# Finished keys kept in SBUF, five shared PSUM places and another order of scores and maxima in an eight-core attention and expert kernel

## The chip, the cores and the metric

The kernel runs on the 8 cores of one Trainium2 chip. The metric is the device time of the slowest core in microseconds (us), less being better. The cores don't talk to each other: each computes 256 of the 2048 rows of the result and reads all it needs itself.

## What is computed

x is one sequence of 2048 rows of 128 values. After a layer norm it goes through an attention layer with 16 heads of 64 and, beside it, through a layer of 8 experts with top-2 routing; both are added to x.

```python
def reference(x, w_qkv, w_fproj, b_fproj, w_out, b_out, w_router, w_gate, w_down):
    xn = layernorm(x)
    # attention: 16 heads of 64
    q, k, v = heads(xn @ w_qkv.T)
    fenc = fourier @ w_fproj.T + b_fproj          # sines and cosines of the position: "waves"
    q = q * cos + rotate_half(q) * sin + fenc
    k = k * cos + rotate_half(k) * sin + fenc
    a = softmax(q @ k.T * 64 ** -0.5) @ v
    attn = a @ w_out.T + b_out
    # experts: top 2 of 8, with a capacity per expert
    gates = softmax(xn @ w_router.T)
    hidden = silu(xn @ w_gate.T)
    ffn = sum(combine[:, e] * (hidden @ w_down[e].T) for e in range(8))
    return x + attn + ffn
```

## The kernel before

**Tiling.** The heads are taken two at a time, in 8 pairs: one head lies in the upper 64 partitions, the other in the lower 64. A core's 256 query rows stand against all 2048 keys. A *turn* is 256 keys (two blocks of 128) of one pair; a pair has 8 turns, so there are 64 turns, and b = 8 * pair is the first turn of a pair. Places in a pair are given below as "turn 0" to "turn 7" of eight. Keys are made in four chunks c of 512.

**Products.** Values that must be exact are held as a high part in a reduced fp32 format and the rest as a low part (`kh`/`kl`, `qh`/`ql`, `wh`/`wl`, `xh`/`xl`), and a product takes three matmuls.

**Order.** Every engine walks through one list, EVENTS, and does its own part of each event. The list is written by `make_plan` from tables of numbers: an event with the number -9 stands in the turn b - 9, that is nine turns ahead of its pair. Within a turn come the part `rows`, then `cols`, then `full`. Engines wait for each other by semaphores only, and each takes its instructions strictly in the order of the list.

**Events that the change or the prediction touches:**

- `S` t: the 16 score products of turn t (L383, helper `mm`, called from `scores`) into `scores_at`, which exists once, so that PE waits for the ACT exponential of the turn before (L601, `exps`). The POOL engine adds the exponentials up for the denominators (`add_up`, L301); in the last pair DVE does.
- `O` t: exponentials times values (`values`, into `oT`), both turns of an even and odd pair together in the even turn.
- `kk`, `kf`, `kl`: a chunk of the next pair's keys. `kk`: three products into one of two PSUM banks `k_bank`, DVE multiplies by the sines into `k_sin` (L823), which a DMA from SP's queue puts in turned order into `k_turn`, and by the cosines in place (L824). `kf`: PE adds the waves' part with one more product (helper `waves`), DVE adds `k_turn` (L831), ACT takes the high part `kh` (L666). `kl`: DVE takes the low part (L837).
- `mx`: products of high parts alone for an upper estimate of each row's largest score, two matmuls (one a head) whose rows DVE reduces (L848). `mq`: the negative maxima (`mneg`) are turned by PE into `mq`, which the scores take in.
- `qp`, `qs`, `ql`: the pair's queries, and their steps on DVE, POOL, ACT and POOL. `v`: two blocks of values for two pairs. `wh`, `wl`, `wn`: high part (ACT), low part (POOL) and load of the weights.
- `fold`, `den`: the two halves of the sums are added (POOL), PE sums them over the partitions, DVE inverts them (L880). `oc`: ACT copies `oT` (L698). `pj`: the output projection of a head (L892 adds it up).
- `lg`: router logits, 12 products of 8 columns for four blocks. `lt`, `rank`, `ct`, `hd`, `ex`: softmax, ranking, places, hidden layer and experts, in the last pair's turns (`EXPERT_AT`).

`mx`, `qp`, `v`, `lg`, `mq`, `den`, `pj`, `hd`, `ct`, `ex` and some events of the start share a *ring* of three PSUM banks in the order of the list; before it writes to a place, PE waits until the event that had it has been read. The start (layer norm, the first pair's keys and maxima) is written out by hand in START.

## Time and profile before

| | |
|---|---|
| median of 3 runs | 314.27 us (313.27 to 315.62) |
| the profiled execution | 314.43 us |
| its slowest core, first to last instruction (core 1) | 312.6 us, mean granted clock 0.956 |
| all cores | 307.5 to 312.6 us |
| busy: PE / DVE / POOL / ACT | 281.4 / 205.6 / 157.9 / 129.7 us |
| chain that ended last | PE 71%, DVE 9%, ACT 6%, DMA 4%, POOL 3% |

All views are of core 1. "Idle" in brackets behind a row of the timeline is the engine's time without work ahead of that row, with what ended it. PE is the engine of the products; on it matmuls overlap, so the start of the next row tells more than a row's length. A clock of 1.00 is 2.4 GHz, 0.50 is 1.2 GHz.

### The profile page before, as it was taken

The page shows a single profiled execution, that of the slowest core. Times are in us where ns is not written, and L with a number is a line of the kernel's source. Part 1 is how long each engine was busy: PE and PEld are TensorE (multiplying, and loading weights), DVE is VectorE, ACT ScalarE, POOL GpSimd, SP SyncE. Part 2 cuts the span into 40 slices and gives each one's busy share as a digit, 9 for nine tenths or more (in the row PEclk, how much of TensorE's full clock was granted, in tenths as well). Part 3 has the DMA queues.
Part 4 walks back from the last instruction along what each step waited for, and adds up shares of the span by engine and source line. Part 5 has one row for each costly group of instructions (what it writes and reads, how often), then busy time and mean ns, then how long its engine had stood idle before and what let it go on. Part 6 is the DMA issues. An engine that isn't in the chain of part 4 may idle for free.

```text
span 312.6 us, 6403 instructions; the slowest of 8 cores (307.5 to 312.6 us)
## 1 busy us (share of the span) xinstructions
PE 281.4 (90%) x2494; PEld 209.2 (67%) x2494; DVE 205.6 (66%) x421; ACT 129.7 (41%) x202; POOL 157.9 (50%) x101
## 2 busy tenths in 40 slices
PE   7577987799898999999999999999999999997994
PEld 7454555567676767776777677767676777864653
DVE  1854655667667886788678677766876676067582
ACT  1457342325353444354534553364435334231211
POOL 0242202356747685778568856885697657400000
PEclk9978999699999999999999999999999999697899
DMA  6992002501224121112111311131111110000000
GB/s 119 300 283 107 0 1 61 142 17 36 59 60 156 34 63 35 36 34 61 34 36 36 77 32 30 43 77 31 30 45 34 35 29 8 2 0 2 0 2 18
DMA packets 10573, 17.21 MB, mean 55 GB/s; under 512 B 2630, under 2 KB 4264, under 8 KB 10288
## 3 DMA queue, kind: packets, MB, share of 16 engines
q1 hardware_dynamic: 10544, 16.81, 20.5%
q8 instruction: 20, 0.33, 0.5%
q14 instruction: 9, 0.07, 0.1%
HBM read 9.33 MB, written 0.13 MB: 30 GB/s over the span
## 4 chain that ended last, share of the span: by engine, by line
PE 71%; DVE 9%; ACT 6%; DMA 4%; POOL 3%; issue 3%; SPq 1%; DVEq 0%; ACTq 0%
PE ring L383 22%; PE scores_at L383 21%; PE oT L383 17%; PE k_bank L383 11%; DMA probs<-in_x 3%; DVE mparts L848 3%; POOL sums L301 2%; ACT probs L601 2%; DVE acc L892 1%; ACT v L689 1%; ACT probs L639 1%; DMA k_turn<-k_sin 1%; SPq L314 1%; DVE cos L751 1%; DVE k_bank L831 1%
## 5 line engine op out<-in xcount | busy, mean ns | idle before, releaser
L301 POOL TENSOR_TENSOR sums<-sums,probs 128x1024 f32<-128x1024 f32 x42 | 100.2, 2387 | 37.8 <-ACT probs L601 37.1
L848 DVE TENSOR_REDUCE mparts<-ring 128x1 f32<-128x512 f32 x128 | 82.4, 685 | 52.4 <-PE ring L383 51.1
L601 ACT ACTIVATE probs<-scores_at 128x1024 f32<-128x1024 f32 x64 | 65.8, 1027 | 77.5 <-PE scores_at L383 75.5
L383 PE MATMUL oT<-probs,v 128*64 128x256 f32 x512 | 64.1, 393 | 0.0
L383 PEld LDWEIGHTS oT<-probs,v 128*64 128x64 f32 x512 | 34.6, 140 | 22.0 <-issue 8.1
L383 PE MATMUL scores_at<-qh,kh 64*128 64x256 f32 x256 | 43.5, 337 | 3.5 <-ACT probs L601 3.5
L383 PEld LDWEIGHTS scores_at<-qh,kh 64*128 64x128 f32 x256 | 24.8, 190 | 18.4 <-issue 9.9
L383 PE MATMUL ring<-kh,qh 64*128 64x512 f32 x128 | 28.4, 438 | 9.6 <-DVE acc L892 4.0
L383 PE MATMUL scores_at<-ql,kh 64*128 64x256 f32 x256 | 36.8, 284 | 0.0
L383 PE MATMUL scores_at<-mq,share 64*128 64x256 f32 x256 | 36.8, 284 | 0.0
L383 PE MATMUL scores_at<-qh,kl 64*128 64x256 f32 x256 | 36.7, 283 | 0.0
L666 ACT CAST kh<-k_bank 128x512 fp32r<-128x512 f32 x32 | 18.8, 587 | 40.7 <-DVE k_bank L831 38.2
L301 POOL TENSOR_TENSOR sums<-probs 128x1024 f32<-128x1024 f32 x7 | 16.7, 2385 | 21.4 <-ACT probs L601 21.4
L383 PEld LDWEIGHTS scores_at<-ql,kh 64*128 64x128 f32 x256 | 25.2, 193 | 0.1
L383 PEld LDWEIGHTS scores_at<-qh,kl 64*128 64x128 f32 x256 | 25.0, 192 | 0.0
L383 PEld LDWEIGHTS scores_at<-mq,share 64*128 64x128 f32 x256 | 25.0, 191 | 0.0
L831 DVE TENSOR_TENSOR k_bank<-k_bank,k_turn 128x512 f32<-128x512 f32 x28 | 19.4, 692 | 7.3 <-DMA k_turn<-k_sin 4.7
L383 PEld LDWEIGHTS ring<-kh,qh 64*128 64x128 f32 x128 | 12.5, 185 | 17.1 <-issue 6.2
L824 DVE TENSOR_TENSOR k_bank<-k_bank,cos 128x512 f32<-128x512 f32 x32 | 22.0, 689 | 0.8 <-PE k_bank L383 0.8
L689 ACT COPY v<-ring 128x512 f32<-128x512 f32 x32 | 18.6, 588 | 8.9 <-PE ring L383 8.8
L921 POOL TENSOR_TENSOR wl<-w_raw,wh 128x384 fp32r<-128x384 f32 (+1 forms) x8 | 8.6, 1070 | 22.0 <-ACT wh L628 22.0
L383 PE MATMUL ring<-wvh,xh 128*128 128x256 f32 x64 | 19.5, 305 | 0.0
(136 smaller groups left out, 453.3 us busy)
## 6 DMA issues: line engine op xcount, KB each, us to landing
k_turn<-k_sin SPq DMA_DIRECT2D x112, 64.0 KB, 2.1
w_raw<-in_w SPq DMA_DIRECT2D x6, 192.0 KB, 2.6
probs<-in_x SPq DMA_DIRECT2D x4, 256.0 KB, 7.1
cos<-in_cos SPq DMA_DIRECT2D x4, 256.0 KB, 7.6
sin<-in_sin SPq DMA_DIRECT2D x4, 256.0 KB, 9.1
swapped<-in_swapped SPq DMA_DIRECT2D x1, 1024.0 KB, 12.7
wd<-in_wd SPq DMA_DIRECT2D x1, 1024.0 KB, 5.3
probs<-in_four SPq DMA_DIRECT2D x4, 196.0 KB
```

The source lines that it names most:

```text
L301: eng.tensor_tensor(to, to if n > 1 else old, new, ALU.add).then_inc(summed, 1)
L314: sp.dma_start(dst, src).then_inc(s, 16)
L383: return pe.matmul(o, l, r, start=start, stop=stop, skip_group_check=True)
L601: act.activation(probs[:, t % SLOTS, :, :, :].rearrange("p a b c -> p (a b c)"), scores_at[:, :, :].rearrange("p a b -> p (a b)"), ACT.Exp ...
L639: ins = act.activation(x[:, b, :], x[:, b, :], ACT.Identity, scale=stats[:, 2, b:b + 1], bias=stats[:, 3, b:b + 1])
L666: act.copy(kh[p % 2][:, CHUNK * c:CHUNK * (c + 1)], k_banks[n % 2][:, :]).then_inc(k_high_done, 1)
L689: act.copy(v[g % 2][:, V_BLOCKS * s:V_BLOCKS * (s + 1), :], to[:, :]).then_inc(emptied["act"], 1)
L751: ins = dve.tensor_tensor(beats[:, :, e, some], gates[:, :, some], this, op)
L824: dve.tensor_tensor(k, k, cos[:, at], ALU.mult).then_inc(k_roped, 1)
L831: dve.tensor_tensor(k, k, k_turns[n % 2][:, :], ALU.add).then_inc(k_summed, 1)
L848: dve.tensor_reduce(mparts[:, OWN_BLOCKS * h + i_q, c:c + 1], to[:, :], AX.X, ALU.max).then_inc(emptied["dve"], 1)
L921: pool.tensor_tensor(wl[p % 2][:, some], w_raw[:, some], wh[p % 2][:, some].bitcast(F32), ALU.subtract).then_inc(wl_done, 1)
```

## The change

**Keys** of pairs 1 to 7 no longer stay in PSUM. The new event `kp` makes the three products in a shared place; DVE writes the sine part to `k_sin` and the cosine part to one of three SBUF buffers `k_cos`; the place is free after that. The waves' part comes from a table `fenc` of all 2048 positions, made once (`fe`, four chunks), which POOL adds (`kw`). `ka`: DVE adds `k_turn`, ACT takes `kh`; both of DVE's inputs now lie in SBUF, as do those of `kl`. PE's product with the waves is gone for these pairs.

**Places.** The two `k_bank`s join the ring once the first pair's keys are done: five places.

**Heads side by side.** `pj` issues the matmuls of both heads in turns. `mq` takes two full matmuls from a widened copy of the maxima, which ACT makes (new event `me`).

**Order.** `mx` stands ahead of `S` in every turn, `kh`'s cast (`ACT`) in the turn just before the first `mx` that reads it, and `qh` and `ql` are events of their own, a turn or two after `qs`. `fold` and, from the third pair on, `wl` go from POOL to DVE; the last pair's sums go to POOL but for one.

**Router.** Its 8 columns are appended to the last group's value weights (264 columns a block, one block a place); `lg` is gone. `wd` is loaded into the space of `swapped`. At the end, the last exponentials' share of the denominators stands behind the last `O`.

```diff
-KEYS_AT, FIRST_KEYS_AT = (-11, -9, -7, -5), (-9, -8, -7, -5)
-MAX_AT = ((-8, 0, 0), (-7, 0, 1), (-6, 1, 0), (-5, 1, 1), (-4, 2, 0), (-3, 2, 1), (-2, 3, 0), (-1, 3, 1))
+KEYS_AT, FIRST_KEYS_AT = (-13, -11, -9, -7), (-9, -8, -7, -6)
+WAVES_AT, FIRST_WAVES_AT = (-12, -10, -8, -6), (-8, -7, -6, -5)
+TURNED_AT, FIRST_TURNED_AT = (-10, -8, -6, -4), (-7, -6, -4, -3)
+MAX_AT = ((-9, 0, 0), (-8, 0, 1), (-7, 1, 0), (-6, 1, 1), (-5, 2, 0), (-4, 2, 1), (-3, 3, 0), (-2, 3, 1))
...
+        rows.get(t, []).sort(key=lambda ev: ev[0] not in ("kl", "kw", "mx"))
...
+def make_places():
+
+    slot, before, free = {}, {}, [(n, None) for n in range(RING_SLOTS)]
+    for ev in EVENTS:
+        if ev in (("kn", 0, CHUNKS - 2), ("kn", 0, CHUNKS - 1)):
+            free.append((RING_SLOTS + ev[2] % 2, ev))
+        elif in_ring(ev):
+            slot[ev], before[ev] = free.pop(0)
+            free.append((slot[ev], ev))
+    return slot, before
...
 @block.tensor
+                elif kind == "kp":
+                    _, p, c = ev
+                    w, at = slice(P * K, P * (K + 1)), slice(CHUNK * c, CHUNK * (c + 1))
+                    if c == 0:
+                        pe.wait_ge(wl_done, p + 1)
+                    last = three(to[:, :], wh[p % 2][:, w], wl[p % 2][:, w], xh[:, at], xl[:, at])
...
                     for i in range(OWN_BLOCKS):
-                        last = mm(to[:, D * i:D * (i + 1)], o_raw[ROWS[h], P * i:P * (i + 1)], wo[ROWS[h], p, :])
+                        for h in range(2):
+                            last = mm(slot(("pj", p, h))[:, D * i:D * (i + 1)], o_raw[ROWS[h], P * i:P * (i + 1)], wo[ROWS[h], p, :])
...
 @block.scalar
+                elif kind == "ka":
+                    _, p, c = ev
+                    n = CHUNKS * (p - 1) + c
+                    act.wait_ge(k_summed, n + 1)
+                    if p >= 2:
+                        act.wait_ge(scores_done, TURNS * (p - 2) + 2 * c + 2)
+                    act.copy(kh[p % 2][:, CHUNK * c:CHUNK * (c + 1)], k_coss[n % COSS][:, :]).then_inc(k_high_done, 1)
...
 @block.vector
+                elif kind == "kp":
...
+                    dve.tensor_tensor(k_sins[n % 2][:, :], to[:, :], swapped[:, at], ALU.mult).then_inc(k_sined, 1)
...
+                    dve.tensor_tensor(k_coss[n % COSS][:, :], to[:, :], cos[:, at], ALU.mult).then_inc(emptied["dve"], 1)
+                elif kind == "ka":
...
+                    k = k_coss[n % COSS][:, :]
+                    dve.wait_ge(k_fenced, n + 1)
+                    dve.wait_ge(turn_here[n % 2], 64 * (n // 2 + 1))
+                    dve.tensor_tensor(k, k, k_turns[n % 2][:, :], ALU.add).then_inc(k_summed, 1)
...
 @block.gpsimd
+                elif kind == "kw":
...
+                    k = k_coss[n % COSS][:, :]
...
+                    wait_read(pool, ("kp", p, c))
+                    pool.tensor_tensor(k, k, fenc[:, CHUNK * c:CHUNK * (c + 1)], ALU.add).then_inc(k_fenced, 1)
```

**DVE in turn 2 of a pair** (turn 26 of the 64). `mparts` are the maxima, `inverse` is the read of the denominators. Before:

```order
L848 TENSOR_REDUCE mparts<-ring1 128x1 [waits ring_filled]
L848 TENSOR_REDUCE mparts<-ring2 128x1 [waits ring_filled]
L880 RECIPROCAL inverse<-ring0 128x4 [waits ring_filled]
L837 TENSOR_TENSOR kl0<-k_bank1,kh0 128x512 [waits k_high_done,ring_read_dve]
L892 SCALAR_TENSOR_TENSOR acc<-ring1,inverse,acc 128x128 [waits ring_filled]
```

And now:

```order
L922 TENSOR_REDUCE mparts<-ring1 128x1 [waits ring_filled]
L922 TENSOR_REDUCE mparts<-k_bank0 128x1 [waits ring_filled]
L954 RECIPROCAL inverse<-ring2 128x4 [waits ring_filled]
L347 TENSOR_TENSOR wl1<-w_raw,wh1 128x384 [waits wh_done,ring_read_dve]
L904 TENSOR_TENSOR k_cos2<-k_cos2,k_turn0 128x512 [waits turn_here0,k_fenced]
L910 TENSOR_TENSOR kl0<-k_cos2,kh0 128x512 [waits k_high_done]
```

The low weights and the sum that finishes a chunk of keys now stand behind the read of the denominators.

**PE at the end of the same turn**; `ones,sums` are the denominators. Before:

```order
L383 MATMUL oT<-probs,v1 64x256 x3
L383 MATMUL ring0<-ones,sums 64x1 [waits folded,ring_read_act]
L383 MATMUL ring0<-ones,sums 64x1 x7
L383 MATMUL scores_at<-qh0,kh1 128x256 [waits exp_done]
L383 MATMUL scores_at<-qh0,kh1 128x256
```

And now:

```order
L430 MATMUL oT<-probs,v1 64x256 x3
L430 MATMUL ring2<-ones,sums 64x1 [waits folded,ring_read_dve]
L430 MATMUL ring2<-ones,sums 64x1 x7
L430 MATMUL k_bank1<-kh0,qh1 128x512 [waits k_high_done,ring_read_dve,ring_read_act]
L430 MATMUL ring0<-kh0,qh1 128x512 [waits ring_read_act]
L430 MATMUL scores_at<-qh0,kh1 128x256 [waits exp_done]
```

PE's next work after the denominators was the scores; it is now the maxima's products of a chunk whose `kh` is made in this turn.

**ACT in turn 0**, where the pair before is finished (`o_raw`). Before:

```order
L601 ACTIVATE probs<-scores_at 128x1024 [waits summed,values_done,scores_done]
L698 COPY o_raw<-oT 128x256 [waits ring_filled,values_done]
L601 ACTIVATE probs<-scores_at 128x1024 [waits summed,values_done,scores_done]
L666 CAST kh0<-k_bank1 128x512 [waits scores_done,k_summed]
L689 COPY v0<-ring0 128x512 [waits ring_filled]
```

And now:

```order
L656 ACTIVATE probs<-scores_at 128x1024 [waits summed,values_done,scores_done]
L764 COPY o_raw<-oT 128x256 [waits ring_filled,values_done]
L720 CAST kh0<-k_cos1 128x512 [waits scores_done,k_summed]
L656 ACTIVATE probs<-scores_at 128x1024 [waits summed,values_done,scores_done]
```

The cast to `kh` has moved from behind the next turn's exponential to just behind the copy of `oT`.

## Rows read from the trace of the kernel before

**Rows 1.** Timeline of ACT (start, length in us): exponentials of turns 0, 8, 48, 56, 63

```profile
52.48 1.02 ACT L601 ACTIVATE probs<-scores_at 128x1024 f32<-128x1024 f32 x1
...
89.27 1.02 ACT L601 ACTIVATE probs<-scores_at 128x1024 f32<-128x1024 f32 x1 [0.57 <-PE scores_at L383]
...
240.01 1.03 ACT L601 ACTIVATE probs<-scores_at 128x1024 f32<-128x1024 f32 x1 [0.57 <-PE scores_at L383]
...
272.27 1.02 ACT L601 ACTIVATE probs<-scores_at 128x1024 f32<-128x1024 f32 x1 [1.83 <-PE scores_at L383]
...
304.51 1.03 ACT L601 ACTIVATE probs<-scores_at 128x1024 f32<-128x1024 f32 x1 [1.99 <-DVE sums L301]
```

**Rows 2.** Timeline of PE, turns 26 and 27: denominators, scores, projection, maxima, waves, keys

```profile
158.10 0.58 PE L383 MATMUL ring<-ones,sums 128*64 128x1 f32 x16
...
158.61 0.39 PE L383 MATMUL scores_at<-qh,kh 64*128 64x256 f32 x2
...
159.67 0.71 PE L383 MATMUL ring<-wo,o_raw 64*128 64x128 f32 x8
...
160.97 0.50 PE L383 MATMUL ring<-kh,qh 64*128 64x512 f32 x2 [0.59 <-DVE acc L892]
...
161.40 0.50 PE L383 MATMUL k_bank<-four,wf 98*128 98x512 f32 x1
...
161.74 0.40 PE L383 MATMUL k_bank<-xh,wh 128*128 128x512 f32 x1
```

**Rows 3.** Timeline of DVE in the same turns

```profile
158.73 0.18 DVE L880 RECIPROCAL inverse<-ring 128x4 f32<-128x4 f32 x1 [1.02 <-PE ring L383]
...
158.95 0.69 DVE L837 TENSOR_TENSOR kl<-k_bank,kh 128x512 fp32r<-128x512 f32 x1
...
160.31 1.25 DVE L892 SCALAR_TENSOR_TENSOR acc<-ring,inverse,acc 128x128 f32<-128x128 f32 x4 [0.67 <-PE ring L383]
```

**Rows 4.** Timeline of ACT: copy of oT, cast of kh, cast of qh

```profile
151.87 0.37 ACT L698 COPY o_raw<-oT 128x256 f32<-128x256 f32 x1 [1.08 <-PE oT L383]
...
155.16 0.59 ACT L666 CAST kh<-k_bank 128x512 fp32r<-128x512 f32 x1 [1.12 <-DVE k_bank L831]
...
172.85 0.41 ACT L679 CAST qh<-q_sum 128x256 fp32r<-128x256 f32 x1 [2.18 <-POOL q_sum L934]
```

**Rows 5.** Timeline of PE: values, the scores behind them, scores that waited

```profile
149.87 1.95 PE L383 MATMUL oT<-probs,v 128*64 128x256 f32 x16
...
151.75 0.39 PE L383 MATMUL scores_at<-qh,kh 64*128 64x256 f32 x2
...
174.72 0.39 PE L383 MATMUL scores_at<-qh,kh 64*128 64x256 f32 x2 [0.33 <-ACT probs L601]
```

**Rows 6.** Groups by line (busy us, mean ns, idle before): POOL's sums and folds

```profile
L301 POOL TENSOR_TENSOR sums<-sums,probs 128x1024 f32<-128x1024 f32 x42 | 100.2, 2387 | 37.8 <-ACT probs L601 37.1
...
L307 POOL TENSOR_TENSOR sums<-sums 128x512 f32<-128x512 f32 x7 | 8.9, 1275 | 0.5
```

**Rows 7.** Busy time and granted clock (PEclk) of six stretches of core 1

```profile
25.90:29.30 3.40, 1.79 (x8) 1.03 (x7) 1.29 (x2) 3.37 (x6) 0.00 (x0) 0.99 0.05 22
29.30:32.70 3.40, 3.40 (x14) 2.78 (x13) 1.39 (x2) 0.98 (x3) 2.38 (x1) 0.50 0.02 5
80.50:83.90 3.40, 2.20 (x18) 1.25 (x18) 1.67 (x3) 2.30 (x4) 1.71 (x3) 1.00 0.50 117
264.80:268.20 3.40, 2.68 (x32) 2.33 (x28) 0.91 (x3) 1.58 (x3) 2.17 (x2) 1.00 0.02 5
268.20:275.00 6.80, 6.80 (x40) 5.39 (x42) 0.58 (x2) 1.21 (x2) 1.72 (x2) 0.50 0.00 0
285.20:292.00 6.80, 6.07 (x23) 3.25 (x24) 4.34 (x16) 0.18 (x1) 0.00 (x0) 0.50 0.00 0
```

The columns are the stretch, its length, and busy time and instructions of PE, PEld, DVE, ACT and POOL, then PEclk, DMA share and GB/s.

**Rows 8.** Groups by line: one of the router's three kinds of product

```profile
L383 PE MATMUL ring<-wr_low,xh 128*128 128x8 f32 x16 | 4.3, 272 | 0.0
```

**Rows 9.** Timeline of PE in the start: maxima behind DVE's reductions

```profile
44.11 0.50 PE L383 MATMUL ring<-kh,qh 64*128 64x512 f32 x2 [0.48 <-DVE mparts L848]
```

More of the change, by code:

```diff
@@ L107, in make_plan @@
         b = TURNS * p
+        first = p == 1
         for c in range(CHUNKS):
-            at(full, b + (WAVES_AT, FIRST_WAVES_AT)[p == 1][c], "kf", p, c)
-            at(full, b + (LEFT_AT, FIRST_LEFT_AT)[p == 1][c], "kl", p, c)
+            at(rows, b + (LEFT_AT, FIRST_LEFT_AT)[first][c], "kl", p, c)
+            at(rows, b + (WAVES_AT, FIRST_WAVES_AT)[first][c], "kw", p, c)
     for t in range(ALL):
@@ L115, in make_plan @@
         b = TURNS * p
-        last = p == PAIRS - 1
+        first, last = p == 1, p == PAIRS - 1
         at(cols, b + TURNS, "oc", p)
-        at(cols, b + TURNS - last, "fold", p)
-        at(cols, b + (TURNS if last else DEN_AT), "den", p)
-        at(full, b + WEIGHTS_AT, "wh", p)
-        at(full, b + WEIGHTS_AT, "wl", p)
+        if last:
+            at(full, ALL - 1, "fold", p)
+            at(cols, ALL, "dn")
+            at(cols, ALL, "den", p)
+        else:
+            at(full, b + FOLD_AT, "fold", p)
+            at(cols, b + DEN_AT, "den", p)
         if p >= 2:
-            at(full, b + NEXT_WEIGHTS_AT - TURNS if p > 2 else 0, "wn", p)
-        for s, c, i in FIRST_MAX_AT if p == 1 else MAX_AT:
+            at(full, max(b + NEXT_WEIGHTS_AT, 0), "wn", p)
+            at(rows, b + WEIGHTS_AT, "wh", p)
+            at(cols, b + WEIGHTS_AT, "wl", p)
+        for s, c, i in FIRST_MAX_AT if first else MAX_AT:
             for ev in mx_events(p, c, i):
@@ L148, in make_plan @@
         assert t >= 0
-        if t % TURNS == TURNS - 1 and t < ALL:
-            rows[t] = sorted(rows[t], key=lambda ev: ev[0] != "mx")
+        rows.get(t, []).sort(key=lambda ev: ev[0] not in ("kl", "kw", "mx"))
         plan[t] = rows.get(t, []) + cols.get(t, []) + full.get(t, [])
@@ L438, in waves, with folded_sums @@
                 return mm(to, wf[0:FROWS, :], four[0:FROWS, at], start=False, stop=False)
+            def folded_sums(p, to, stop):
+                pe.wait_ge(folded, p + 1)
+                for i_q in range(OWN_BLOCKS):
+                    for h in range(2):
+                        last = halves(to[:, 2 * i_q + h:2 * i_q + h + 1], sums[:, p % 2, h, 0, P * i_q:P * (i_q + 1)], ones[:, 0:1],
+                                      start=(i_q == 0 and h == 0), stop=stop)
+                return last
             def fill(ev):
@@ L489, in fill @@
                         wait_read(pe, ("xt", s // 2))
-                    w = slice(GROUP * P * g, GROUP * P * (g + 1))
-                    for j in range(V_BLOCKS):
-                        b = V_BLOCKS * s + j
+                    wide = GROUP * P + (EXPERTS if g == LAST_GROUP else 0)
+                    w = slice(GROUP * P * g, GROUP * P * g + wide)
+                    for j in range(V_BLOCKS[g]):
+                        b = V_BLOCKS[g] * s + j
                         at = slice(P * b, P * (b + 1))
-                        last = three(to[:, GROUP * P * j:GROUP * P * (j + 1)], xh[:, at], xl[:, at], wvh[:, w], wvl[:, w])
+                        last = three(to[:, wide * j:wide * (j + 1)], xh[:, at], xl[:, at], wvh[:, w], wvl[:, w])
                 elif kind == "mx":
@@ L527, in fill @@
                     p = ev[1]
-                    pe.wait_ge(folded, p + 1)
-                    final = p == PAIRS - 1
-                    for i_q in range(OWN_BLOCKS):
-                        for h in range(2):
-                            last = halves(to[:, 2 * i_q + h:2 * i_q + h + 1], sums[:, p % 2, h, 0, P * i_q:P * (i_q + 1)], ones[:, 0:1],
-                                          start=(i_q == 0 and h == 0), stop=not final)
-                    if final:
-                        pe.wait_ge(exp_done, ALL)
+                    if p < PAIRS - 1:
+                        last = folded_sums(p, to, True)
+                    else:
                         for j in range(TURN):
@@ L995 @@
     }
-    order = ["x", "w", "wv", "wf", "wo", "bo", "wr", "wg", "wd", "cos", "sin", "swapped", "four", "ident", "tri", "earlier"]
+    order = ["x", "w", "wv", "wf", "wo", "bo", "wg", "wd", "cos", "sin", "swapped", "four", "ident", "tri", "earlier"]
     feeds = []
```

280 lines of the change are left out of this document (149 added, 131 removed).

## The prediction

> **What bounds the kernel now.** I read the clocks of the cores first (0.948 to 0.969, spans within 5 us: no core is odd), then the chain that ended last. PE holds 71% of it, and its busy share is 90%. The exponentials give the calendar [rows 1]: turn 0 at 52.48, turn 8 at 89.27, turn 48 at 240.01, turn 56 at 272.27, turn 63 at 304.51, end at 312.6. So the start takes 52 us, the first pair 36.8, the five pairs from turn 8 to 48 30.15 each, the seventh 32.3, and the last with the end 40.3.
>
> In the five steady pairs PE has work nearly always; there the reader should look only for the places where it waits. There are two kinds. In turn 6 POOL is late with the queries, ACT waits 2.18 for them in order, its exponential comes late and PE waits 0.33, with the maxima ahead of it late too [rows 4, 5]: 0.5 in all. In turn 3 PE waits 0.59 for a place that DVE has yet to read [rows 2]. Outside the steady pairs the clock counts: PE ran at 1.2 GHz from 29.3 to 32.7, from 268.2 to 275.0 and from 285.2 to 292.0 [rows 7].
>
> **What the change takes off PE, per steady pair.** The product with the waves: from its start to the next one 0.34 [rows 2], of which some 0.1 is the change of operands that the key products then pay themselves, so 4 x 0.25 = 1.0. The wait of turn 6: `qh` stands a turn behind `qs`, 0.5. The projection: the wait of 0.59, since five places are cycled instead of three, and its eight instructions in 0.71 become pairs that can run side by side (0 to 0.35; I take 0.2), so 0.8. `mq`: eight half-wide instructions become four full ones, nothing. Together 2.3. POOL loses the fold (1.28) and the low weights and gains four additions of 512 columns (1.28 each [rows 6]); with seven sums of 2.39 and three small steps it comes to under 26 of 33, so POOL alone binds nothing. DVE gets the fold and the low weights, some 1.2 a pair, which its share of 66% leaves room for. Its key instructions change their operands from PSUM to SBUF; no row shows that form beside a working POOL. From 0.1 less to nothing more each would be what the row of `kl` (0.69) and idle-POOL forms suggest; the other bound is below, as a rival.
>
> **What it puts on PE's path.** The maxima's products of a chunk are now the first thing in an odd turn, and their `kh` is cast at the end of the even turn ahead. PE takes its work in order, so whatever delays that cast stops everything. Four places a pair:
>
> - Turn 2 to 3. PE is through with the denominators 0.51 after they start, at 158.61 in the row; DVE starts the reciprocal at 158.73 and its next instruction at 158.95 [rows 2, 3]. Now come the low weights (384 columns, about 0.5 by the 512 columns of `kl`, 0.69), the key sum (0.69), then ACT's cast (0.59 [rows 4]) and a hop of 0.05. PE waits until 0.34 + 0.5 + 0.69 + 0.59 + 0.1 = 2.2 after the denominators. Bounds 2.0 and 2.5.
> - Turn 0 to 1. PE is through with the values at 151.75 [rows 5]; ACT copies `oT` from 151.87 for 0.37 [rows 4] and only then casts `kh`, 0.59: PE waits 1.1.
> - Turn 6 to 7. The two new widening copies stand ahead of the cast. The scores take PE 1.05 (158.61 to 159.67 [rows 2]) and the exponential 1.02 [rows 1], so ACT is free some 2.2 after they begin; copies and cast add 0.9 to 1.1. PE has the values beside that, 1.88 [rows 5], and is through at 2.9: 0.4.
> - Turn 4 to 5. DVE comes loaded from turn 3 (maxima, projection, a chunk, queries): 0.2.
>
> Together 3.9 (3.4 to 4.5). Before, the scores stood in each of these places, and they waited for nothing of the keys.
>
> **The clock.** A wait of 2.2 right behind products of one column is larger than what preceded the fall at 29.3: there PE had been idle 1.61 of the 3.4 us ahead [rows 7]. With 1.2 us idle, from 80.5 to 83.9, the clock stayed. So I expect one fall in each steady pair. The slow stretches in the rows last 3.4 or 6.8 us, and dense work in them takes double: 1.7 to 3.4 lost. I take 1.9, nearest to the row of 29.3, where dense work followed as it does here. Zero stays the lower bound.
>
> The Trainium skill (TensorE: Matmul & The Clock Gate, Why this matters for your kernels) advises to avoid idle gaps over about 3 us, and by that alone 2.2 would cost no clock and a steady pair would take 31.8. The row before 29.3 speaks against it, since 1.61 did.
>
> A steady pair then takes 30.15 - 2.3 + 3.9 + 1.9 = 33.65, five of them 17.5 more than before.
>
> **The rest.**
>
> - Start and first pair. Behind the last key chunk of START stand three pairs of maxima instead of four and four `v` instead of five; that is some 1.4 of work less, and PE's wait of 0.48 for DVE in each of the four rounds [rows 9] mostly goes with the added places: 1.4 + 1.9, less 0.3 for the longer way of the maxima, is 3.0. The first pair of 36.8 holds waits for the turned keys and a slow stretch; its keys are now asked for ahead of turn 0, and nothing in its list is as long as the chain of turn 2: 4 off. Together -7 (-3 to -11). What covers this is the landing of the first turned chunk; if it comes as late as before, most of the 4 is gone.
> - Seventh pair (32.3). The 48 router products go. One of them takes 0.11 of PE from start to start, 5.3, and half of them ran or led into the slow stretch from 268.2 [rows 7, 8]: 2.1 more. Waves and projection 1.5. Against it the waits of turns 0 and 2 (2.9) and, since little is left between scores in turns 51, 53 and 55, waits for the exponential of about 2.5, and again a slow stretch of 1.2: -8.9 + 6.6 = -2.3, and -0.7 for PE's idle from 264.8 to 268.2, ahead of `mq` [rows 7]. -3 (0 to -6).
> - Last pair and end (40.3). Gone: the half speed after 272.3 (1.4) and from 285.2 to 292.0 (3.4), PE's idle in that stretch (0.7) and about as much just ahead of it, as ranking starts earlier [rows 7]; of the 1.99 that ACT idled ahead of the last exponential for DVE's sums [rows 1], 0.5; and the last denominators stand beside the copy of `oT` (0.7). Against it I leave one slow stretch, 1.9. -5.5 (-2 to -8).
>
> **The sum.** 312.6 - 7 + 17.5 - 3 - 5.5 = 314.6 of span. The profiled execution took 314.43 with a span of 312.6, so 1.8 lies around it: 316.4, and since that execution is 0.2 above the median of 314.27, **316 us**.
>
> **Rivals.**
>
> 1. *The clock holds.* If PE's waits don't bring the clock down, the steady pairs take 31.75, and 1.9 each comes off the two last pairs: 316 - 13 = **303**. For it: waits of 1.1 to 1.4 did nothing [rows 7]. Against it: the wait here is 2.2, in every pair.
> 2. *DVE waits for POOL* (slower). Ten DVE instructions a pair (four key sums, four low parts, the fold, the low weights) now read two operands of SBUF while POOL reads SBUF too. Were such an instruction held until POOL's running one is through, it could wait up to 2.39 [rows 6], and two of them stand in the chain of turn 2. One full POOL instruction on the path a pair, 2.4 x 5, and 3 in the other stages, give 316 + 15 = **331**. It decides once one of the ten waits over 1 us in turn 2. For it: POOL works 24 of 33 us. Against it: nothing; no row has such a pair of instructions at once. By the Trainium skill (SBUF — State Buffer, Who interferes with whom) a DVE instruction with two SBUF inputs contends with a GpSimd instruction that reads SBUF, and the later one blocks fully. No row here shows it.
> 3. *The change doesn't lengthen the steady pair*, because `kh` is ready for a reason that I overlook: 30.15 - 2.3 each, no falls: 316 - 29 = **287** to 300 with part of the waits.
> 4. *The reordered start stalls*, on a place or a table part that comes late: 316 + 4, inside the range.
>
> **Chances.** My forecast 0.38 (309 to 322), the clock holds 0.20, DVE waits for POOL 0.34, the third 0.05, the fourth 0.03. A measurement can tell 1% from no change here, that is 311.1 and 317.4. Of my forecast's case I put 0.15 of 0.38 in the band between and 0.06 below it; the first and third rivals are below, the second above. Faster 0.31, same 0.16, slower 0.53. The range runs from 301, which holds most of the first rival, to 333.
>
> **What the profile of the changed kernel would show.** Turn 2: PE idle ahead of the maxima by 2.2, released by ACT's `kh`; if 4 or more, with DVE's low weights or key sum lengthened or late beside a POOL sum, it is the second rival. Turn 0: 1.1, released by the same cast behind the copy of `oT`. PEclk: digits below 9 once a pair; all 9 is the first rival. Exponential of turn 0 near 49.5, of turn 8 near 82, the steady distance 33 to 34. No POOL wait ahead of exponentials. The forecast is wrong if the distance is 30 or less, or above 35.

## The result and the profile after

The changed kernel takes 344.19 us in the median of four runs (340.31 to 349.01) against 314.73 for the kernel before on the same chip. The ratio is **1.083 [1.077, 1.088]**; medians here and below count every execution, while ratios leave out those in which the cores of one die ran at a lower clock (two of these four). That is 8% slower, above the range of 301 to 333. The profiled execution took 340.94 us; its slowest core, core 2, has a span of 339.0 and a mean clock of 0.914.

Busy times, the chain that ended last and the granted clock in 40 slices, from the page of after:

```profile
PE 276.9 (82%) x2389; PEld 213.5 (63%) x2389; DVE 245.0 (72%) x429; ACT 137.3 (40%) x240; POOL 201.8 (60%) x120
...
PE 62%; DVE 19%; ACT 9%; issue 8%; DMA 2%; DVEq 0%; ACTq 0%
...
PEclk9679999699597899989997999799979997996799
```

PE works 4.5 us less than before and DVE 39 us more; DVE's share of the chain went from 9% to 19%. That is the first thing to read here. The clock dips once a pair, as was forecast.

The calendar of the exponentials, ACT's timeline of after, in answer to [rows 1] (turns 0, 8, 48, 56, 63):

```profile
49.78 1.03 ACT L656 ACTIVATE probs<-scores_at 128x1024 f32<-128x1024 f32 x1 [1.48 <-PE scores_at L430]
...
94.20 1.02 ACT L656 ACTIVATE probs<-scores_at 128x1024 f32<-128x1024 f32 x1 [0.83 <-PE scores_at L430]
...
267.91 1.02 ACT L656 ACTIVATE probs<-scores_at 128x1024 f32<-128x1024 f32 x1 [0.95 <-PE scores_at L430]
...
297.63 1.02 ACT L656 ACTIVATE probs<-scores_at 128x1024 f32<-128x1024 f32 x1 [1.35 <-PE scores_at L430]
...
331.66 1.02 ACT L656 ACTIVATE probs<-scores_at 128x1024 f32<-128x1024 f32 x1 [1.99 <-PE scores_at L430]
```

| stage | before | forecast | after | miss |
|---|---|---|---|---|
| start and first pair (to turn 8) | 89.3 | 82.3 | 94.2 | +11.9 |
| five steady pairs (turn 8 to 48) | 150.7 | 168.3 | 173.7 | +5.5 |
| seventh pair (48 to 56) | 32.3 | 29.3 | 29.7 | +0.4 |
| last pair and end | 40.3 | 34.8 | 41.4 | +6.6 |
| span | 312.6 | 314.6 | 339.0 | +24.4 |

The steady pairs, on which most of the working was spent, missed by 1.1 each. The 24 us lie mostly at the two ends. The first pair differs between the cores: 44.3 to 44.4 on four of them, core 2 among them, and 39.6 to 39.7 on the other four (36.2 to 37.2 before, on all eight). So 4.7 of the 11.9 belong to half of the cores only; steady pairs, the seventh and the last agree within 1.1 on all.

**Where it went.** VectorE's groups by line (busy us, mean ns of one, idle before). The first two have one operand in SBUF or none, the next three two:

```profile
L922 DVE TENSOR_REDUCE mparts<-ring 128x1 f32<-128x512 f32 x78 | 51.9, 681 | 4.8 <-PE ring L430 3.4 <-PE k_bank L430 1.3
...
L897 DVE TENSOR_TENSOR k_cos<-ring,cos 128x512 f32<-128x512 f32 x18 | 12.2, 680 | 0.0
...
L904 DVE TENSOR_TENSOR k_cos<-k_cos,k_turn 128x512 f32<-128x512 f32 x28 | 34.2, 1222 | 0.0
L910 DVE TENSOR_TENSOR kl<-k_cos,kh 128x512 fp32r<-128x512 f32 x28 | 30.4, 1087 | 19.7 <-ACT kh L720 19.7
...
L347 DVE TENSOR_TENSOR wl<-w_raw,wh 128x384 fp32r<-128x384 f32 x6 | 10.4, 1736 | 0.5 <-ACT wh L686 0.4
```

The same 512 columns take 0.68 with an operand in PSUM and 1.22 in the mean with both in SBUF. The form is not slower in itself, since the shortest key sum of the 28 takes 0.677; it is a wait inside of the instruction. The timelines of DVE and of POOL around turn 2 of the fourth pair show for what:

```profile
173.48 0.18 DVE L954 RECIPROCAL inverse<-ring 128x4 f32<-128x4 f32 x1 [1.89 <-PE ring L430]
173.70 1.97 DVE L347 TENSOR_TENSOR wl<-w_raw,wh 128x384 fp32r<-128x384 f32 x1
175.59 0.68 DVE L904 TENSOR_TENSOR k_cos<-k_cos,k_turn 128x512 f32<-128x512 f32 x1
```

```profile
172.90 2.35 POOL L342 TENSOR_TENSOR sums<-sums,probs 128x1024 f32<-128x1024 f32 x1
```

POOL's sum ends at 175.25 and the low weights, issued at 173.70, at 175.67. The key sum behind them finds POOL idle and takes 0.68. In the first pair it is the key sum that is caught, again in DVE's and POOL's timelines:

```profile
58.98 2.85 DVE L904 TENSOR_TENSOR k_cos<-k_cos,k_turn 128x512 f32<-128x512 f32 x1
```

```profile
57.36 1.28 POOL L998 TENSOR_TENSOR k_cos<-k_cos,fenc 128x512 f32<-128x512 f32 x1
58.60 2.67 POOL L342 TENSOR_TENSOR sums<-sums,probs 128x1024 f32<-128x1024 f32 x1
```

POOL's sum ends at 61.27, the key sum at 61.83. POOL pays too when it comes second: its additions of 512 columns have a mean of 1.47 here, while the folds of [rows 6] took 1.28.

What stayed at 0.68 beside a working POOL were the instructions with one operand in SBUF or none: the longest of 142 that ran beside one took 0.69.

What hangs on it is PE. Its timeline in the fourth pair has three waits over 0.5:

```profile
166.73 0.47 PE L430 MATMUL k_bank<-kh,qh 64*128 64x512 f32 x1 [1.08 <-ACT kh L720]
...
177.06 0.46 PE L430 MATMUL k_bank<-kh,qh 64*128 64x512 f32 x1 [3.63 <-ACT kh L720]
...
193.27 0.46 PE L430 MATMUL k_bank<-kh,qh 64*128 64x512 f32 x1 [0.82 <-ACT kh L720]
```

The forecast had 1.1, 2.2 and 0.4 for them. The long one stands in turn 2 of all five steady pairs, 3.59 to 3.63. After it the clock falls: the windows (stretch, length, busy time and instructions of PE, PEld, DVE, ACT, POOL, then PEclk, DMA share, GB/s) answer to [rows 7].

```profile
173.40:176.80 3.40, 0.03 (x2) 0.00 (x0) 2.76 (x3) 0.50 (x1) 1.85 (x1) 1.00 0.09 21
176.80:180.20 3.40, 3.14 (x28) 2.83 (x29) 2.51 (x5) 1.14 (x2) 0.34 (x1) 0.70 0.00 0
180.20:183.60 3.40, 3.40 (x27) 3.04 (x27) 2.91 (x7) 0.59 (x1) 2.37 (x2) 0.80 0.08 19
```

0.70 and 0.80 are 3.4 us at 1.2 GHz in all, so 1.7 lost for dense work; the forecast had 1.9. The mean clock from turn 8 to 48 was 0.941, which makes 2.0 a pair.

### The profile page after: what moved, and what is told of

Same layout as the page of the kernel before. It is cut to its first block, busy times and chain, and to the rows that moved or that the text cites. A ratio compares the mean times of both kernels' runs of the same rounds, so it can differ in the third digit from the quotient of the medians.

```text
span 339.0 us, 6261 instructions; the slowest of 8 cores (327.5 to 339.0 us)
## 1 busy us (share of the span) xinstructions
PE 276.9 (82%) x2389; PEld 213.5 (63%) x2389; DVE 245.0 (72%) x429; ACT 137.3 (40%) x240; POOL 201.8 (60%) x120
## 4 chain that ended last, share of the span: by engine, by line
PE 62%; DVE 19%; ACT 9%; issue 8%; DMA 2%; DVEq 0%; ACTq 0%
PE ring L430 20%; PE scores_at L430 18%; PE k_bank L430 13%; PE oT L430 11%; DVE k_cos L904 6%; ACT kh L720 4%; DVE mparts L922 4%; DVE cos L817 2%; DMA probs<-in_x 2%; DVE k_cos L897 1%; DVE k_sin L894 1%; ACT probs L697 1%; ACT xh L671 1%; ACT probs L656 1%; DVE probs L801 1%
## 5 line engine op out<-in xcount | busy, mean ns | idle before, releaser
L342 POOL TENSOR_TENSOR sums<-sums,probs 128x1024 f32<-128x1024 f32 x46 | 114.4, 2486 | 54.1 <-ACT probs L656 52.4
L922 DVE TENSOR_REDUCE mparts<-ring 128x1 f32<-128x512 f32 x78 | 51.9, 681 | 4.8 <-PE ring L430 3.4
L430 PE MATMUL ring<-kh,qh 64*128 64x512 f32 x78 | 32.4, 505 | 20.2 <-ACT kh L720 20.0
L998 POOL TENSOR_TENSOR k_cos<-k_cos,fenc 128x512 f32<-128x512 f32 x28 | 41.3, 1474 | 9.0 <-DVE k_cos L897 9.0
L910 DVE TENSOR_TENSOR kl<-k_cos,kh 128x512 fp32r<-128x512 f32 x28 | 30.4, 1087 | 19.7 <-ACT kh L720 19.7
L430 PE MATMUL k_bank<-kh,qh 64*128 64x512 f32 x50 | 25.3, 510 | 21.4 <-ACT kh L720 21.4
L922 DVE TENSOR_REDUCE mparts<-k_bank 128x1 f32<-128x512 f32 x50 | 34.0, 681 | 2.6 <-PE ring L430 2.5
L904 DVE TENSOR_TENSOR k_cos<-k_cos,k_turn 128x512 f32<-128x512 f32 x28 | 34.2, 1222 | 0.0
L720 ACT CAST kh<-k_cos 128x512 fp32r<-128x512 f32 x28 | 17.3, 618 | 34.8 <-DVE k_cos L904 34.7
L430 PEld LDWEIGHTS scores_at<-mq,share 64*128 64x128 f32 x256 | 28.3, 201 | 0.0
```

What stands on the lines that cost most here:

```text
L342: eng.tensor_tensor(to, to if n > 1 else old, new, ALU.add).then_inc(summed, 1)
L430: return pe.matmul(o, l, r, start=start, stop=stop, skip_group_check=True)
L720: act.copy(kh[p % 2][:, CHUNK * c:CHUNK * (c + 1)], k_coss[n % COSS][:, :]).then_inc(k_high_done, 1)
L904: dve.tensor_tensor(k, k, k_turns[n % 2][:, :], ALU.add).then_inc(k_summed, 1)
L910: dve.tensor_tensor(kl[p % 2][:, at], k_coss[n % COSS][:, :], kh[p % 2][:, at].bitcast(F32), ALU.subtract)\
L922: dve.tensor_reduce(mparts[:, OWN_BLOCKS * h + i_q, c:c + 1], to[:, :], AX.X, ALU.max).then_inc(emptied["dve"], 1)
```

## The experiments

Eighteen runs, told in groups. The theories: **P**, a VectorE instruction with two operands in SBUF waits for the GpSimd instruction that runs beside it, and that is what was missed (this wait is called *the lock* below); **O**, the order alone (the casts right ahead of the maxima) does it; **L**, GpSimd's added load does it. Each ratio is to the kernel before, run on the same chip.

### GpSimd's sums nearly taken away

```diff
-            eng.tensor_tensor(to, to if n > 1 else old, new, ALU.add).then_inc(summed, 1)
+            few = slice(0, 128 if t < ALL - 2 and (p > 1 or n > 1) else 1024)
+            eng.tensor_tensor(to[:, few], (to if n > 1 else old)[:, few], new[:, few], ALU.add).then_inc(summed, 1)
```

In the changed kernel:

> The changed kernel, with GpSimd's sums over the exponentials' tables (all that it adds up but the first of the first two pairs) cut from 1024 columns to 128; most of the softmax denominators is left out, everything else stands in its place. Theory P (a VectorE instruction with two operands in SBUF waits for the GpSimd instruction that runs beside it): the key sum of line 904 falls from a mean of 1.22 us to 0.7, the low weights from 1.74 to 0.5, TensorE's waits for the cast of kh from 41 us to about 20, and the time from 341 to 316 to 324. Theory O (the order alone: the cast stands right ahead of the maxima's products, whatever VectorE's instructions cost): the waits for the cast stay above 35 us and the time above 335.

In the kernel before, as the control:

> The control to the first: the kernel before, with GpSimd's sums cut to 128 columns in the same way (most of the denominators left out). Its VectorE has no frequent instruction with two operands in SBUF, so theories P and O both expect no change, 312 to 316 us. If it falls by more than 3 us, GpSimd's sums cost the kernel before something too, and as much has to be taken off what the first run shows.

Measured: 308.6, **0.978 [0.972, 0.984]**, and for the control 312.6, **0.990 [0.984, 0.996]**. The changed kernel gains 10% by it, the kernel before 1%. That is more than P gave (316 to 324), although the means fell less than expected (the key sum to 0.78 and not 0.7, PE's waits for the cast from 41 to 26 and not 20). The groups of VectorE and PE's wait in turn 2 of a steady pair:

```profile
L911 DVE TENSOR_TENSOR kl<-k_cos,kh 128x512 fp32r<-128x512 f32 x28 | 22.4, 802 | 23.6 <-ACT kh L721 23.6
L905 DVE TENSOR_TENSOR k_cos<-k_cos,k_turn 128x512 f32<-128x512 f32 x28 | 21.9, 782 | 0.0
...
L348 DVE TENSOR_TENSOR wl<-w_raw,wh 128x384 fp32r<-128x384 f32 x6 | 3.5, 580 | 0.5 <-ACT wh L687 0.4
```

```profile
159.21 0.76 PE L431 MATMUL k_bank<-kh,qh 64*128 64x512 f32 x1 [2.22 <-ACT kh L721]
```

The wait is 2.22 where the forecast without a lock had 2.2; the exponential of turn 8 stands at 81.89 where it had 82; a steady pair takes 32.6 (33.65), and from turn 56 to the end 34.2 (34.8). So the forecast was near the time of a kernel in which POOL is out of the way: 316 against 308.6, of which 3 is what the control gained. The seventh pair is the largest difference, 26.3 where it had 29.3. O falls. The cut also takes 105 us of work off GpSimd, so this run alone doesn't tell the lock from GpSimd's load; the next groups do.

### The same operands in another form

```diff
-                    dve.tensor_tensor(k, k, k_turns[n % 2][:, :], ALU.add).then_inc(k_summed, 1)
+                    dve.scalar_tensor_tensor(out=k, in0=k, scalar=1.0, in1=k_turns[n % 2][:, :], op0=ALU.mult, op1=ALU.add).then_inc(k_summed, 1)
```

and so for the low part of the keys.

> The changed kernel with the key sum and the low part written as a scalar_tensor_tensor (times 1.0, then the addition or subtraction) instead of a tensor_tensor: the same two SBUF operands in another form. If it is the two SBUF operands that make VectorE wait for GpSimd: means of 1.1 to 1.3 us as before and 338 to 344 us. If it is the form of the instruction: 0.7 us each and 310 to 320 us.

339.4, **1.080 [1.074, 1.086]**, means of 1.267 and 1.094. It is the operands, not the form.

### Parts of the change undone

The fold and the low weights back on GpSimd:

```diff
-                elif kind == "wl" and ev[1] < 2:
+                elif kind == "fold" and ev[1] < PAIRS - 1:
+                    fold(pool, ev[1])
+                elif kind == "wl":
```

> The changed kernel, with the fold and the low weights of pairs 2 to 7 back on GpSimd, as in the kernel before. Theory P: the low weights' 1.97 us are gone from VectorE ahead of the key sum, but GpSimd gets 0.9 and 1.3 us a pair more, next to which the key sums stand: -4 to -12 us, 329 to 337 us. Theory O: VectorE loses 0.5 us of work ahead of the cast and GpSimd has room: 338 to 341 us. A theory that GpSimd's own load (60% busy, the waves' part added by it) is what the key sum waits for: slower, 343 to 350 us.

334.5, **1.048 [1.036, 1.059]**: about 11 us of the 26, in the range of P. PE's wait in turn 2 falls from 3.6 to 1.8. GpSimd gets more work (busy 220.1 us for 201.8) and the kernel is faster, so its load is not the cause. The low weights behind the key sum instead:

```diff
-            at(cols, b + WEIGHTS_AT, "wl", p)
...
             at(full, b + (TURNED_AT, FIRST_TURNED_AT)[first][c], "ka", p, c)
+            if p < PAIRS - 1 and c == 2:
+                at(full, b + TURNS + WEIGHTS_AT, "wl", p + 1)
```

> The changed kernel, with the low weights moved behind the key sum of the same turn on VectorE. Theory P: the low weights took 1.97 us beside GpSimd's sum ahead of the key sum in turn 2 of a pair, 0.5 without it; behind the key sum they no longer stand before the cast, but the key sum itself now starts beside GpSimd's sum, so it takes on part of the delay: TensorE's wait there falls from 3.6 to between 1.7 and 3.1 us, six times, 328 to 338 us. Theory O with low weights that cost what their columns cost (0.5): the wait falls by 0.5, 338 to 341 us.

343.7, **1.081 [1.072, 1.091]**, no gain: less than either theory gave. The figures are of core 0 (mean clock 0.927; the slowest core had 0.853). Five of the six low weights now take 0.55, but the key sum, first in line, is caught in their place: mean 1.44, 2.08 in turn 2 of a steady pair. PE's wait there falls from 3.6 to 3.15, just outside of P's range and what O gave, so it is the durations and not the time that speak for P. Among instructions that can all be held, order chooses which one waits. The last pair's sums back on VectorE:

```diff
-                if ev == ("S", ALL - 1):
-                    add_up(dve, ALL - 2)
+                if kind == "S" and ev[1] > TURNS * (PAIRS - 1):
+                    add_up(dve, ev[1] - 1)
...
-                if kind == "S" and ev[1] < ALL - 2:
+                if kind == "S" and ev[1] < TURNS * (PAIRS - 1):
                     add_up(pool, ev[1])
```

> The changed kernel, with the sums of the last pair back on VectorE, as before. VectorE gets five instructions of 1.2 us (6 us) in the last pair, but GpSimd is idle there, so that the comparisons of line 817 are not held up (6.56 us for 15 in the changed kernel's trace). Theory P: exponential 56 to the end takes 38 to 40.5 us instead of 41.4, 338 to 341 us in all. If VectorE's load decides there: 343 to 346 us.

334.9, **1.067 [1.059, 1.074]**, 6 us, twice what I expected. The comparisons of the ranking, which stand on VectorE ahead of the fold that PE waits for (3.57 in the changed kernel, gone here), run together in 2.22 instead of 6.56. DVE's timelines of the changed kernel and of this run:

```profile
301.07 6.56 DVE L817 TENSOR_TENSOR cos<-gates 128x128 f32<-128x128 f32 x15
```

```profile
300.91 2.22 DVE L819 TENSOR_TENSOR cos<-gates 128x128 f32<-128x128 f32 x15
```

Small instructions are caught like large ones. Two of the fifteen were, one of 48 and one of 64 columns: 2.39 and 2.37, where they took 0.20 and 0.22 in the kernel before. Each was nearly a full GpSimd sum late.

### One part of the change put into the kernel before

The fold and low weights on VectorE there:

```diff
-                elif kind == "fold" and ev[1] == PAIRS - 1:
+                elif kind == "fold":
                     fold(dve, ev[1])
+                elif kind == "wl" and ev[1] >= 2:
...
+                    dve.tensor_tensor(wl[p % 2][:, some], w_raw[:, some], wh[p % 2][:, some].bitcast(F32), ALU.subtract).then_inc(wl_done, 1)
```

> The kernel before with one part of the change alone: the fold of pairs 0 to 6 and the low weights of pairs 2 to 7 moved from GpSimd to VectorE, each an instruction with two operands in SBUF. Theory P: beside GpSimd's sums of 2.4 us they take up to 3 us each instead of 0.5 and 0.7, but VectorE has a quarter of its time free and only what stands behind them waits: 316 to 322 us. Without the lock: 311 to 315 us, since GpSimd loses 2.3 us a pair.

314.6, **1.001 [0.998, 1.005]**. P expected a few us more, and that missed. In the order of the kernel before none of the fourteen instructions ran beside one of GpSimd's, and they took 0.558 and 0.683 in the mean. So this run shows what they cost alone, and tests nothing of the lock. Router columns and heads side by side, as the change has them:

```diff
-V_BLOCKS = CHUNK // (GROUP * P)
+V_BLOCKS = (2, 2, 2, 1)
...
-                        last = mm(to[:, D * i:D * (i + 1)], o_raw[ROWS[h], P * i:P * (i + 1)], wo[ROWS[h], p, :])
+                        for h in range(2):
+                            last = mm(slot(("pj", p, h))[:, D * i:D * (i + 1)], o_raw[ROWS[h], P * i:P * (i + 1)], wo[ROWS[h], p, :])
```

> The kernel before with two small parts of the change alone: the router's columns in the last values' product, and the heads' projections side by side in two places. Keys, sums, GpSimd and order as before. By the savings of the prediction (0.8 us a pair for the projection, about 3 us for the router's products): 305 to 310 us against 315.5. If the heads' products cost the same side by side: 311 to 314 us.

315.6, **1.005 [1.002, 1.008]**, above both expected ranges. The steady pairs before the router's take 30.0, as without it, so products side by side save nothing there, and the wait for a place ahead of the maxima stays (5.4 us in seven times). The pair without `lg` takes 27.8 instead of 32.3, but the two in which the last values are made take 32.4 and 34.1 instead of 30.0 and 30.3. With three places, the sixteen fills of one block cost more than the router saves; PE waits 4.6 us for ACT's copies of the logits. What makes up the rest of the loss was not tried.

GpSimd's addition of the waves' part alone, with keys in PSUM (`kw` on the turned key):

```diff
+                elif kind == "kw":
...
+                    pool.wait_ge(turn_here[n % 2], 64 * (n // 2 + 1))
+                    k = k_turns[n % 2][:, :]
+                    pool.tensor_tensor(k, k, fenc[:, CHUNK * c:CHUNK * (c + 1)], ALU.add).then_inc(k_fenced, 1)
```

The table `fenc` for all positions and `wd` in the space of `swapped` come with it, as in the change.

> The kernel before with one part of the change in a form without a VectorE instruction of two operands in SBUF: keys stay in PSUM, and in pairs 2 to 7 GpSimd adds the table of the waves' part to the turned key in SBUF, so that the waves' product (24 of 512 columns) is gone from TensorE. GpSimd gets the same 1.3 us a chunk as in the changed kernel. Theory P: no VectorE instruction grows, TensorE saves 0.24 us 24 times: 306 to 311 us against 315.5 of before. Theory L (GpSimd's added load is what slowed the changed kernel): slower than before, 318 us or more.

339.2, **1.080 [1.075, 1.086]**: P's time missed by 28 us, though what it says of durations holds. No VectorE instruction grows:

```profile
L953 POOL TENSOR_TENSOR k_turn<-k_turn,fenc 128x512 f32<-128x512 f32 x24 | 30.7, 1280 | 17.2 <-DMA k_turn<-k_sin 17.1
...
L842 DVE TENSOR_TENSOR k_bank<-k_bank,k_turn 128x512 f32<-128x512 f32 x28 | 19.4, 694 | 21.5 <-POOL k_turn L953 16.6 <-DMA k_turn<-k_sin 4.9
```

Here GpSimd waits for the DMA (17.1) and VectorE for GpSimd (16.6), and behind them the cast, the exponential and PE. The same addition that stands beside the DMA in the changed kernel stands in a row with it here. With the projection and the addition a turn earlier:

```diff
-KEYS_AT, FIRST_KEYS_AT = (-11, -9, -7, -5), (-9, -8, -7, -5)
+KEYS_AT, FIRST_KEYS_AT = (-12, -10, -8, -6), (-9, -8, -7, -5)
+FENCED_AT = (-10, -8, -6, -4)
```

> The kernel before with GpSimd adding the waves' table to the turned key, keys in PSUM, as in the earlier run, but with the key projections one turn earlier and GpSimd's addition a turn ahead of VectorE's key sum. Theory P with the earlier run's waits (the turned key landed 4.5 to 5.8 us after VectorE's product, GpSimd then stood in front of the key sum, the cast and the exponential): with a turn in between the chain is off the way, 306 to 312 us. Theory L (GpSimd's load slows whatever the order): 325 us or more.

354.7, **1.129 [1.125, 1.133]**. Slower still, against P's forecast: PE now waits 8.6 for the low part of two chunks earlier to free one of only two banks, in the same turn. Another load on GpSimd can cost as much as the lock, by semaphores that the profile names; in the changed kernel VectorE's idle time ahead of the key sums was 0.0, so that isn't what happened there. The two runs show a cost of this variant only.

### Repairs

Key sums and casts of pairs 2 to 7 a turn earlier:

```diff
-TURNED_AT, FIRST_TURNED_AT = (-10, -8, -6, -4), (-7, -6, -4, -3)
+TURNED_AT, FIRST_TURNED_AT = (-11, -9, -7, -5), (-7, -6, -4, -3)
```

> The changed kernel, with the key sums and casts of pairs 2 to 7 one turn earlier, so that a turn lies between a cast and the maxima's products that read it; VectorE has the same instructions with two operands in SBUF. Theory P+O (the lengthened instructions cost time only where they stand on the way to the cast, right ahead of the maxima): TensorE's waits for the cast fall from 41 us to under 12, six pairs lose 3 to 4 us each, 316 to 324 us. Theory P alone as a load (VectorE's lengthened work is what bounds a pair, wherever it stands): the waits move to other instructions of VectorE, 332 us or more.

337.0, **1.071 [1.060, 1.082]**. The waits for the cast fell from 41 us to 6.6, yet only 4 us came of it: the second theory, P as a load. VectorE's lengthened work now holds up the places (mean of the key sums 1.57, of the low weights 2.32), and PE waits for its reductions, products and weights instead. With the fold and low weights on GpSimd too (both diffs together):

> The one-turn-earlier casts together with the fold and the low weights back on GpSimd. If what the two give adds up (8 us by the earlier run of the second): 308 to 316 us. If both remove the same wait ahead of the cast: the time of the first alone within 3 us.

322.8, **1.027 [1.022, 1.033]**, in neither of the two ranges: 17 us for both together, where they gave 4 and 11 alone. And with the last pair's sums on VectorE (the three diffs):

> The changed kernel with the casts a turn earlier, fold and low weights on GpSimd, and the last pair's sums on VectorE. 322.8 us with the first two; the third gave 6 to 8 us by itself: 314 to 318 us, the time of the kernel before, with 8 instructions of two SBUF operands a pair left on VectorE.

313.4, **0.995 [0.992, 0.998]**. To these the weights a turn earlier:

```diff
-WEIGHTS_AT, NEXT_WEIGHTS_AT = -14, -20
+WEIGHTS_AT, NEXT_WEIGHTS_AT = -15, -20
```

> The kernel with the three repairs, and the next pair's weights split one turn earlier. In the run with three repairs TensorE waited 14 us in six places for GpSimd's low weights, queued behind a sum of 2.4 us, ahead of the key projection. If that wait is on the path: 301 to 307 us. If the keys' own chain or VectorE comes last as soon as it is gone: 309 to 313 us.

314.0, **0.997 [0.994, 1.000]**: PE's 14 us of waiting for the low weights went, and its waits for the product with the cosines grew from 6 us to 12 and those for the folds from 1.5 to 6.4. And the same with the sums cut short, as at the start:

> The same kernel with GpSimd's sums cut to 128 columns (most of the softmax denominators left out), which takes most of the lock away. If theory P still costs the repaired kernel something: 8 us or more below the run beside it, with key sums of 0.8 us instead of 1.6. If the room between cast and maxima hides the lengthened instructions: within 4 us of it, no more than the control gained in the kernel before (3 us).

**0.898 [0.893, 0.903]**, 282 us against 314: 10% below the run beside it, where the control had gained 1%. So the room did not hide the lock; the key sums fall from a mean of 1.82 to 0.73. Beyond the control some 28 us are gained. The waits for the folds are 5 us of them; how the rest divides between the lock and GpSimd's 97 us of work that went with it is not shown. The next group cuts the hold and not the work.

### GpSimd's instructions in pieces

```diff
-            eng.tensor_tensor(to, to if n > 1 else old, new, ALU.add).then_inc(summed, 1)
+            pieces = 2 if t < TURNS * (PAIRS - 1) else 1
+            for m in range(pieces):
+                part = slice(1024 // pieces * m, 1024 // pieces * (m + 1))
+                ins = eng.tensor_tensor(to[:, part], (to if n > 1 else old)[:, part], new[:, part], ALU.add)
+            ins.then_inc(summed, 1)
```

> The repaired kernel (casts and weights earlier, fold and low weights on GpSimd, last sums on VectorE), with each of GpSimd's sums of 1024 columns cut into two instructions of 512 (1.3 us each by the additions of 512 columns that the traces show, 0.2 us more for a sum). Theory P: a VectorE instruction with two SBUF operands waits for the one GpSimd instruction that runs, so at most 1.3 us instead of 2.4: key sums from a mean of 1.8 to 1.2 to 1.4 us, 304 to 310 us against 311.5 to 315. If it has to wait for GpSimd's whole queue, or if VectorE's time is not what bounds a pair: 312 to 318 us.

> The same with four instructions of 256 columns (0.73 each, 2.9 for a sum instead of 2.4): key sums of about 1.0 us, but GpSimd gets 0.5 us a sum more. Theory P: 300 to 312 us. If GpSimd's load or its own waits decide: above the run with two pieces.

> The changed kernel itself, with GpSimd's sums cut into two instructions and nothing else. Theory P: key sums from 1.22 to about 1.0 us, low weights from 1.74 to 1.0 to 1.3, TensorE's waits for the cast from 41 to about 33 us: 328 to 336 us against 341. If the length of one GpSimd instruction doesn't matter: 339 to 345 us.

Two pieces in the repaired kernel: 306.1, **0.971 [0.967, 0.976]**, the fastest complete kernel of the study, 3% below the kernel before. Four: 317.1, **1.007 [1.004, 1.010]**, slower than P gave. The key sums of one, two and four pieces, count and duration ns (min/median/max), from the view of one line:

```profile
L904 DVE TENSOR_TENSOR k_cos<-k_cos,k_turn x28: 673/2192/2916, 52.9 to 265.9; 128x512 f32<-128x512 f32 x28
```

```profile
L908 DVE TENSOR_TENSOR k_cos<-k_cos,k_turn x28: 675/1600/1762, 47.0 to 256.3; 128x512 f32<-128x512 f32 x28
```

```profile
L908 DVE TENSOR_TENSOR k_cos<-k_cos,k_turn x28: 681/1149/1370, 52.1 to 266.8; 128x512 f32<-128x512 f32 x28
```

The maximum follows the length of the piece (2.39, 1.29, 0.73): it is 0.5 to 0.6 above it each time. VectorE waits for the one instruction that runs, then it gets in, though another stands behind. GpSimd has more work in the faster kernel (busy 220.6 us for 206.8), so the 3% don't come from less load. With four pieces it is busy 235.7 us, PE waits 19.6 for its folds (10.4 with two, 6.4 with one), and the gain is eaten.

In the changed kernel itself two pieces gave 334.3 and 336.0, too few for an interval. The time is where P put it, by another way than expected: PE's waits for the cast stay at 40.1, the key sums at 1.19; the low weights fall from 1.74 to 1.01. The steady pairs take 35.2, no less than before. What falls is the first pair, to 36.4 to 39.2 on all cores, where half of them had 44.4 and the other half 39.7, and the seventh, to 28.2 from 29.7 (medians of the cores).

## Why the prediction was wrong

**The step that failed** is "From 0.1 less to nothing more each", the price of VectorE's key instructions with SBUF operands, and with it the 0.5 for the low weights. They measured 0.54 and 0.40 more (1.22 and 1.09 against 0.68), the low weights 1.2 more. The second rival had the mechanism and the direction, at 0.34 against 0.38 for my own case: with a mechanism that nothing in the profile spoke against, that was too little, and its price of 331 was too low as well. The rival's price had one full instruction in each steady pair and 3 us elsewhere; the table shows 1.1 a pair above the forecast, since most of the ten wait at places where PE has other work, and 18.5 at the ends (on the profiled core of the run without sums turn 8 comes 12.3 earlier and the last pair is 7.2 shorter). In the first pair all keys of a pair stand in a row with no spare turn; in the last one POOL's sums, moved there by the change, met fifteen small comparisons that I had not counted among the ten. The forecast's other terms were not exact either: without GpSimd's sums the kernel takes 7 us less than 316, of which the control accounts for 3. Some 4 us of error the other way made the miss smaller.

Point by point:

- *Start*: exponential 0 near 49.5, measured 49.78. The saving of 3 was right, since the median of the cores went from 50.9 to 47.9; that core 2 met the number itself is in part luck, as the cores lie between 43.8 and 50.0.
- *First pair*: 8 at 82, measured 94.20; 81.89 without the sums. Right but for the lock.
- *Turn 2 to 3*: 2.2, measured 3.6; 2.2 without the sums. The sum's other terms (0.34, 0.69, 0.59) held; the term of the low weights, 0.5, was 1.97.
- *Turn 0 to 1*: 1.1, measured 1.08. *Turn 6 to 7*: 0.4, measured 0.8, its key sum took 1.22. *Turn 4 to 5*: 0.2, measured 0.24 and 0.26 in two of the five pairs, nothing in the others.
- *Clock*: 1.9 a pair, measured 1.7 for one and 2.0 in the mean of five. That the long wait would bring it down was right, and the first rival is out; 1.0 to 1.1 us of idle did nothing here either. The Trainium skill (TensorE: Matmul & The Clock Gate, Why this matters for your kernels) puts the harmful gap above about 3 us. The changed kernel's gap of 3.6 agrees with it. The run without sums does not: its clock fell to 1.2 GHz behind its gap of 2.2, which leaves 0.80 for the stretch around it (columns as above), and the measurement decides.

```profile
154.70:161.70 7.00, 4.78 (x53) 4.08 (x55) 3.77 (x7) 2.04 (x3) 1.05 (x2) 0.80 0.14 30
```

- *Savings of 2.3*: with 5.5 of waits and 2.0 of clock on 30.15 a pair of 34.7 means savings of 2.9. Which of the terms gave them was not shown; the projection's share gave nothing in the kernel before.
- *Seventh pair*: -3, measured -2.6, by luck: without the sums it is -6.0, so two errors cancel. (The sum's 2.9 for the waits of turns 0 and 2 should be 3.3 by its own figures, 1.1 and 2.2; they took 4.8.) *Last pair*: -5.5, measured +1.1; 34.2 without the sums, which is -6.1.
- *POOL alone binds nothing*: true of its semaphores, wrong of what its instructions hold up without one.

By the Trainium skill (SBUF — State Buffer, Who interferes with whom) a DVE instruction with two SBUF inputs contends with a GpSimd instruction that reads SBUF, and the later one is blocked. The traces agree: 0.68 became up to 2.85, and instructions with one SBUF operand stayed at 0.68.

## What to carry to other kernels

Before moving a VectorE operand from PSUM to SBUF, or a two-operand instruction onto VectorE, lay its place against GpSimd's timeline: in this kernel it cost up to a full GpSimd instruction wherever they met, however small it was. Look first at stages with no slack, such as a first pair or a tail of tiny instructions. If both must stay, shorten GpSimd's instructions (half the length gave 3%, a quarter lost it again, as GpSimd's busy time rose by 15 us), and give every cast a turn of room, but expect that room moves such a load and doesn't remove it.

## What the runs showed of the hardware

- A held VectorE instruction ends 0.4 to 0.6 us after GpSimd's (175.67 after 175.25; 61.83 after 61.27), so most of its own time (0.56 and 0.68 alone) follows the release. It gets in between two GpSimd instructions queued back to back: with two pieces the longest key sum took 1.76, not the 2.6 of both, and the second piece is lengthened instead (1.73 for 1.29 in the case at 144.2).
- The profile shows the hold as duration, not as idle time or a wait: PE's waits within the pairs are put down to ACT's cast for the most part, and none of them to GpSimd. Only the same line's minimum (0.677) beside its mean (1.222) gives it away.
- Cutting a sum of 1024 columns in two costs GpSimd little in itself: in the fastest kernel two pieces in a row took as little as 2.50, against 2.39 for the whole in the kernel before. In the mean a piece took 1.48 there, as some were held by VectorE.
